# Spreading the projections, turns and squares of a 64-wide attention stage over three places of each head pair, and giving VectorE two of ScalarE's PSUM copies

## The edit

Every quad gets three places, A behind its first two scores, B behind PV and R, C behind its last two scores. Each QK step is now a half (two banks, q or k of one row tile), and the eight halves stand one to a place from quad 1 C to quad 4 A. The TURNs of the next block stand one to a place from quad 5 B to quad 7 C, so the last is no longer in quad 0. V stands at 0 B, twice at 0 C, and at 1 A. TURN_X and Y stand together at 1 B. VectorE copies the second bank of V and the turned q; ScalarE keeps the first bank of V and the turned k. In VectorE's order the SUMs of a place stand before its squares and norms.

```diff
@@ -3583,8 +3583,8 @@
         xn_ready, xT_filled, xT_ready = sem("xn_ready"), sem("xT_filled"), sem("xT_ready")
         qk_filled, qk_drained, qk_ready = sem("qk_filled"), sem("qk_drained"), sem("qk_ready")
         squared, sq_read = sem("squared"), sem("sq_read")
-        turn_filled, turn_drained = sem("turn_filled"), sem("turn_drained")
-        v_filled, v_drained = sem("v_filled"), sem("v_drained")
+        turn_filled, q_turned, k_turned = sem("turn_filled"), sem("q_turned"), sem("k_turned")
+        v_filled, v_low, v_high = sem("v_filled"), sem("v_low"), sem("v_high")
         s_filled, exp_done, r_done, z_ready = sem("s_filled"), sem("exp_done"), sem("r_done"), sem("z_ready")
         summed = sem("wide_summed")
         root_in, ln_done, root_out = sem("root_in"), sem("ln_done"), sem("root_out")
@@ -3602,57 +3602,75 @@
                  (scales[:, 0, :], A[w["qs"]].rearrange("(c a) o d -> c (a o d)", a=2)),
                  (scales[:, 1, :], A[w["ks"]].rearrange("(c a) o d -> c (a o d)", a=2)), (bo_t[:], rows(A[w["bo"]]))]
 
+        HALVES_AT = {(1, "C"): (0, 0), (2, "A"): (0, 1), (2, "B"): (1, 0), (2, "C"): (1, 1), (3, "A"): (2, 0),
+                     (3, "B"): (2, 1), (3, "C"): (3, 0), (4, "A"): (3, 1)}
+        NORMS_AT = {(2, "C"): 0, (3, "A"): 1, (3, "C"): 2, (4, "C"): 3}
+        TURNS_AT = {(5, "B"): 0, (5, "C"): 1, (6, "A"): 2, (6, "B"): 3, (6, "C"): 4, (7, "A"): 5, (7, "B"): 6, (7, "C"): 7}
+
+        def bench_steps(Q, place, prev, nxt):
+            if Q == 0 and place == "A" and not prev:
+                for c in range(FIRST_TURNS, C):
+                    yield "TURN", c, 0
+            if Q == 0 and place == "B":
+                yield "V", 0
+            if Q == 0 and place == "C":
+                yield "V", 1
+                yield "V", 2
+            if Q == 1 and place == "A":
+                yield "V", 3
+            if Q == 1 and place == "B":
+                if nxt:
+                    yield "TURN_X",
+                if prev:
+                    yield "Y",
+            if nxt and (Q, place) in HALVES_AT:
+                yield "QK", *HALVES_AT[Q, place]
+            if nxt and (Q, place) in TURNS_AT:
+                yield "TURN", TURNS_AT[Q, place], 1
+
+        def norm_steps(Q, place, nxt):
+            if nxt and (Q, place) in HALVES_AT:
+                t, i = HALVES_AT[Q, place]
+                yield "SQUARES", t, i
+                if i:
+                    yield "ROOT", t
+            if nxt and (Q, place) in NORMS_AT:
+                yield "LNEXP", NORMS_AT[Q, place]
+                yield "NORM", NORMS_AT[Q, place]
+
         def schedule(prev, nxt):
             yield "START",
             for Q in range(C):
                 pv = Q or prev
                 yield "S", 4 * Q
                 yield "S", 4 * Q + 1
-                if Q == 0 and not prev:
-                    for c in range(FIRST_TURNS, 4):
-                        yield "TURN", c, 0
-                if nxt and Q in (2, 3, 4, 5):
-                    yield "LNEXP", Q - 2
+                yield from bench_steps(Q, "A", prev, nxt)
                 yield "SUM", Q, 0
-                if nxt and Q in (2, 3, 4, 5):
-                    yield "NORM", Q - 2
+                yield from norm_steps(Q, "A", nxt)
                 if pv:
                     yield "PV", (Q - 1) % C
                     yield "R", (Q - 1) % C
+                yield from bench_steps(Q, "B", prev, nxt)
                 yield "S", 4 * Q + 2
                 yield "S", 4 * Q + 3
                 if pv:
                     yield "Z", (Q - 1) % C
+                yield from norm_steps(Q, "B", nxt)
+                yield from bench_steps(Q, "C", prev, nxt)
                 yield "SUM", Q, 1
                 yield "SUM", Q, 2
-                if Q == 0:
-                    if not prev:
-                        for c in range(4, C - 1):
-                            yield "TURN", c, 0
-                    for t in range(TPB):
-                        yield "V", t
-                    yield "TURN", C - 1, 0
-                    if nxt:
-                        yield "LN",
-                    if prev:
-                        yield "Y",
-                if nxt:
-                    if Q == 1:
-                        yield "TURN_X",
-                    if Q in (1, 2, 3, 4):
-                        yield "QK", Q - 1
-                        yield "SQUARES", Q - 1
-                        yield "ROOT", Q - 1
-                    for c in {5: (0, 1), 6: (2, 3, 4), 7: (5, 6)}.get(Q, ()):
-                        yield "TURN", c, 1
+                if nxt and Q == 0:
+                    yield "LN",
+                yield from norm_steps(Q, "C", nxt)
 
         def first_part():
             yield "START",
             yield "LN",
             yield "TURN_X",
             for t in range(TPB):
-                yield "QK", t
-                yield "SQUARES", t
+                for i in range(2):
+                    yield "QK", t, i
+                    yield "SQUARES", t, i
                 yield "ROOT", t
                 if t:
                     yield "LNEXP", t - 1
@@ -3734,10 +3752,11 @@
                 def do(b, step, *a):
                     n, o = b + 1, b - 1
                     if step == "START" and not at_start(b, -1):
-                        drained = b * (2 * C) + 2 * (C - 1) if not at_start(b, NB) else NB * (2 * C)
+                        drained = (b + 1) * C if not at_start(b, NB) else NB * C
                         if at_start(b, 0):
-                            drained = 2 * FIRST_TURNS
-                        user[0] = user[1] = (turn_drained, drained)
+                            drained = FIRST_TURNS
+                        user[0] = (q_turned, drained)
+                        user[1] = (k_turned, drained)
                     if step == "TURN_X":
                         pe.wait_ge(xn_ready, n + 1)
...
@@ -3746,11 +3765,11 @@
                         last.then_inc(xT_filled, 1)
                         user[0] = (xT_ready, n + 1)
                     if step == "QK":
-                        t = a[0]
+                        t, half = a
                         pe.wait_ge(xT_ready, n + 1)
-                        if at_start(b, -1) and t == 0:
+                        if at_start(b, -1) and t == 0 and half == 0:
                             pe.wait_ge(setup_act, 4)
-                        for j in range(4):
+                        for j in (2 * half, 2 * half + 1):
                             i = (4 * t + j) % 6 if at_start(b, -1) else j % 2
                             bench_free(i)
                             nc.tensor.matmul(qk_bank(b, 4 * t + j), xnT[:, t * P:(t + 1) * P],
@@ -3771,7 +3790,7 @@
                             bench_free(j)
                             nc.tensor.matmul(bench[:, j, :], xnT[:, t * P:(t + 1) * P],
                                              wT[:, 2, j * S:(j + 1) * S], start=True, stop=True).then_inc(v_filled, 1)
-                            user[j] = (v_drained, b * (2 * TPB) + (2 * t + j + 1))
+                            user[j] = ((v_low, v_high)[j], b * TPB + (t + 1))
                     if step == "TURN":
                         c, later = a
                         m = n if later else b
@@ -3782,12 +3801,13 @@
                                 last = nc.tensor.transpose(bench[:, i, t * P:(t + 1) * P],
                                                            qk[:, t, i, c * P:(c + 1) * P], ident[:])
                             last.then_inc(turn_filled, 1)
-                            user[i] = (turn_drained, m * (2 * C) + (2 * c + i + 1))
+                            user[i] = ((q_turned, k_turned)[i], m * C + (c + 1))
                     if step == "S":
                         u = a[0]
                         Q, kb = u // 4, u % 4
                         if kb == 0:
-                            pe.wait_ge(turn_drained, b * (2 * C) + 2 * (Q + 1))
+                            pe.wait_ge(q_turned, b * C + (Q + 1))
+                            pe.wait_ge(k_turned, b * C + (Q + 1))
                         if u >= 2 or not at_start(b, 0):
                             pe.wait_ge(exp_done, b * UNITS + (u - 1))
                         for hh in range(2):
@@ -3800,7 +3820,8 @@
                         c = b if Q < C - 1 else o
                         pe.wait_ge(exp_done, c * UNITS + 4 * (Q + 1))
                         if Q == 0:
-                            pe.wait_ge(v_drained, (c + 1) * (2 * TPB))
+                            pe.wait_ge(v_low, (c + 1) * TPB)
+                            pe.wait_ge(v_high, (c + 1) * TPB)
                         if not (at_start(c, 0) and Q == 0):
                             pe.wait_ge(z_ready, c * C + Q)
                         for kb in range(TPB):
@@ -3848,17 +3869,17 @@
                             act.wait_ge(v_filled, n * (2 * TPB))
                         nc.scalar.copy(xnT[:], bench[:, 0, :]).then_inc(xT_ready, 1)
```

(46 more changed lines are left out.)

## The computation

```python
q, k, v = heads(x @ Wq.T), heads(x @ Wk.T), heads(x @ Wv.T)   # 16 heads x 64
q = l2norm(q) * q_scale;  k = l2norm(k) * k_scale
attn = softmax((q @ k.T) * 64 ** -0.5)
x = x + (attn @ v).reshape(b, n, 1024) @ Wo.T + bo             # x was layer-normed before q, k, v
```

## The kernel as it stood

| | before |
|---|---|
| median of 3 executions | 5969.06 us (5959.76 to 5975.39) |
| profiled execution | 5992.94 us, span 5991.1 us |
| PE busy | 4914.4 us (82%) |
| VectorE (DVE) busy | 3606.2 us (60%) |
| ScalarE (ACT) busy | 3411.5 us (57%) |
| scores S, PE, L3795 | 509.8 us, x2048 |
| PV, PE, L3808 | 467.7 us, x2048 |
| exponentials, ACT, L3909 | 493.9 us, x512, 1016 ns each |
| SUM on DVE, L3966 | 313.6 us x256 and 156.8 us x128, 1225 ns each |

### Profiler output for the unedited kernel

How to read it: one execution, slowest core, us unless ns; L and a number is a source line. 1 busy time by engine, 2 the same in 40 slices (tenths; PEclk the granted TensorE clock), 3 DMA queues, 4 the chain that set the end, 5 groups by cost and what they waited for, 6 DMA issues and landing times. The chain is left out here.

```text
span 5991.1 us, 94073 instructions
## 1 busy us (share of the span) xinstructions
PE 4914.4 (82%) x29844; PEld 2497.7 (42%) x29844; DVE 3606.2 (60%) x7288; ACT 3411.5 (57%) x5484; POOL 1396.0 (23%) x1388
## 2 busy tenths in 40 slices
PE   6999679569899958848888568799999999999568
PEld 2222278424444438822222246343343343333345
DVE  5334453487777774347777661666666666665661
ACT  5999634435555534437888422656666666665322
POOL 1111045424344305522323066000000000000056
PEclk8999879779999969979999777899999999999777
DMA  3222121213323221132222212100000000000212
GB/s 81 63 63 63 39 56 40 68 53 96 94 87 89 88 52 40 39 82 62 51 62 63 67 35 42 45 1 0 0 0 0 0 0 0 0 0 0 66 35 44
DMA packets 227984, 264.36 MB, mean 44 GB/s; under 512 B 36842, under 2 KB 194378, under 8 KB 221320
## 3 DMA queue, kind: packets, MB, share of 16 engines
q1 hardware_dynamic: 184276, 194.33, 12.0%
q0 software_dynamic: 43392, 66.05, 6.0%
HBM read 163.33 MB, written 96.12 MB: 43 GB/s over the span
## 5 line engine op out<-in xcount | busy, mean ns | idle before, releaser
L3909 ACT ACTIVATE prob_wide<-slot_wide 128x1024 f32<-128x1024 f32 x512 | 493.9, 1016 | 150.7 <-PE slot_wide L3795 150.7
L2172 ACT ACTIVATE prob_decay<-slot_decay 128x640 f32<-128x640 f32 x512 | 358.8, 705 | 341.5 <-PE slot_decay L2019 340.3
L3258 POOL DMA_INDIRECT xg_choice_b<-xn_rows_choice_b,ids_choice_b x64 | 80.4, 1256 | 1999.3 <-DVE ids_choice_b L3533 1980.1
L996 ACT ACTIVATE prob_rms<-slot_rms 128x1024 f32<-128x1024 f32 x512 | 504.0, 1092 | 56.3 <-PE slot_rms L839 53.9
L2506 DVE TENSOR_TENSOR slot_decay<-slot_decay,dtab_decay 128x512 f32<-128x512 f32 (+3 forms) x1024 | 454.1, 493 | 126.5 <-PE slot_decay L1998 100.1
L996 ACT ACTIVATE prob_relative<-slot_relative 128x1024 f32<-128x1024 f32 x512 | 497.8, 1049 | 48.7 <-PE slot_relative L839 47.1
L3795 PE MATMUL slot_wide<-qT_wide,kT_wide 64*128 64x512 f32 x2048 | 509.8, 616 | 2.7 <-ACT prob_wide L3909 2.7
L1361 DVE TENSOR_TENSOR prob_relative<-prob_relative,rtab_relative 128x1024 f32<-128x1024 f32 (+1 forms) x256 | 394.8, 1548 | 131.0 <-ACT prob_relative L996 122.8
L3808 PE MATMUL obank_wide<-prob_wide,v_wide 128*64 128x512 f32 x2048 | 467.7, 599 | 1.8 <-DVE zT_wide L3980 1.8
L3966 DVE TENSOR_TENSOR sums_wide<-sums_wide,prob_wide 128x1024 f32<-128x1024 f32 x256 | 313.6, 1225 | 31.3 <-ACT prob_wide L3909 2.7
L3882 ACT ACTIVATE rinv_wide<-rbank_wide 128x512 f32<-128x512 f32 x128 | 76.4, 597 | 409.5 <-PE rbank_wide L3819 409.5
(11 more groups left out here) (861 smaller groups left out, 10480.0 us busy)
## 6 DMA issues: line engine op xcount, KB each, us to landing
scratch_decay<-parts_decay SPq DMA_DIRECT2D x192, 128.0 KB, 2.4
qst_decay<-scratch_decay SPq DMA_DIRECT2D x128, 128.0 KB
scratch_rms<-parts_rms SPq DMA_DIRECT2D x96, 128.0 KB, 2.4
kst_rms<-scratch_rms POOLq DMA_DIRECT2D x96, 128.0 KB, 5.5
kst_decay<-scratch_decay SPq DMA_DIRECT2D x192, 64.0 KB
kin_decay<-scratch_decay SPq DMA_DIRECT2D x192, 64.0 KB
scratch_relative<-parts_relative SPq DMA_DIRECT2D x96, 128.0 KB, 2.4
kst_relative<-scratch_relative POOLq DMA_DIRECT2D x96, 128.0 KB, 6.0
```

Of the source, the lines that this page charges most:

```text
L996: nc.scalar.activation(prob[:, Q % 2, p:G:2, at:at + m], slot[:, u % 3].rearrange("p (k c) -> p k c", k=2)[:, :, 0:m], ACT.Exp).then_inc(e ...
L2172: nc.scalar.activation(prob[:, Q % 2, j, 0:c1 - c0], slot[:, u % 3, c0:c1], ACT.Exp).then_inc(exp_done, 1)
L3909: nc.scalar.activation(prob[:, Q % 2, u % 4, :], slot[:, u % 2, :], ACT.Exp).then_inc(exp_done, 1)
```

## A guess before measuring

The prediction took TensorE to set the pace (busy 472.5 of 500 us): about 8 us a block removed, less about 1 and 0.4 us of new waits, net 6.5 to 7 over 15 blocks, about 101 us: 5868 us, between 5838 and 5900.

## Measured

The kernel needs nearly the same time, 0.43% more.

The changed kernel took 5993.43 us (median of 14 executions, 5979.1 to 6031.33) against 5968.61 us for the kernel before (14 executions, 5958.12 to 5990.6): ratio 1.0043, 95% interval 1.0026 to 1.0060. It is slower by about 25 us, where 101 us less had been forecast.

A forecast was written before the change was run, and what follows sets the result against it.

The forecast's parts named there:

- The wait for the turned input itself: Quad 1 B: TensorE waits about 1 us for the layer norm, since the output projection now comes after it.
- the sum: Per block in the 64-wide stage: about 8 us removed, less added waits, net 6.5 to 7 us over 15 blocks.
- The savings: Per block on TensorE: QK places, turned input, TURN and V together give back about 8 us.
- The four places with four QK banks: Four QK banks at one place take 4.34 us; four such places give back 0.6 to 0.8 each, about 2.8.
- The wait of 1.25 us for the turned input: TensorE's 1.25 us wait for the turned input disappears behind the output projection, which now fills it.
- the bank waits of TURN: Three or four TURN pairs wait 0.81 us for the copy of q, a third TURN less often: about 3.5 us.
- V, from which a few tenths were expected: Value projection: faster emptying of its banks gives a few tenths of a us a block.
- the 1.4 us of new waits: Added per block: about 1 us for the layer norm at quad 1 B, 0.4 us for the third V's bank.
- the bank of the third V: Third value projection of a block: an added wait of 0.4 us for its bank.
- The rival that was named: In-order VectorE falls behind, sums late at R in several quads, each block loses 1.5 us net: about 5992 us; slower 0.02.

## Review

### Why the prediction was wrong

**The cause.** The change makes the kernel slower because the copy of the last bank of the value projection (V) went to VectorE, where it stands behind the layer norm of the next block. The first PV of a block (probabilities times v) waits for that copy: TensorE is idle about 5.45 us in each of 15 blocks, and its clock falls to 0.50, so that this PV takes on average 5.99 us instead of 3.65. That is 5.45 + 2.34 = 7.8 us a block, against some 6.3 us that the rest of the change saves: a block went from 112.8 to 114.3 us, and 15 times 1.5 us is the 22 us by which the stage grew. With only this one copy given back to ScalarE the kernel took 5905.32 us, 0.9878 of the kernel before (0.9856 to 0.9900); with the copy left on VectorE and only the layer norm put behind it, 5907.21 us (0.9839 to 0.9917).

**The step that failed.** The prediction did ask what waits for the layer norm, and took the one reader that its data has: the turned input, behind PV in quad 1 (place B), with about 1 us of waiting. It did not ask what else stands behind the norm in VectorE's order, and put the wait at the first PV at nothing; it was 5.45 us. The fourth V stands in quad 1 just before that PV (place A); on ScalarE, where that copy had been, no layer norm exists, so its place in the schedule did no harm. Moving the copy to VectorE put 5.37 us of unrelated work (4124.07 to the copy's start at 4129.44) ahead of it, and for 4.7 us of that the bank was full. The wait for the turned input itself, which the prediction counted, is 0.90 us when the norm is put behind the copy, and nothing when the copy is on ScalarE. The Trainium skill has the rule in "PSUM — Partial Sum Buffer", section "Engine vs sequencer instructions": the queues of ScalarE and VectorE are strict first in, first out. By that rule the trace agrees: the copy's bank was ready at 4124.8, and the copy ran directly after the last piece of the norm.

**What was left out of the sum.** No term of the sum had a clock other than 1.00, since the steady blocks of the kernel before had shown no other. A wait of 5.45 us is enough to lose it: around one such wait the windows of the trace show 1.00, then 0.74, then 0.50 through most of PV, and 1.00 again 6 us after work resumed. With five useless matmuls in the wait, and the wait as long as it was, PV took 3.65 us in every block and the stage was 33.9 us shorter (1795.8 to 1761.9). So about a third of the 106.5 us that the misplaced copy cost the stage (1795.8 us, against 1689.3 with that copy given back to ScalarE) is the clock, and two thirds the wait. The Trainium skill, "TensorE: Matmul & The Clock Gate", section "What's actually happening", says that the throttled clock is the engine's default and that activity releases it; that run agrees.

**The savings.** They were argued in the main rightly and forecast too large. From row to row of TensorE a block saves about 7.7 us, where about 8 had been forecast. The four places with four QK banks took 4.34 us each, and as many banks now take 3.83: 2.0 in all, where 2.8 had been forecast, since two banks set between other work take 1.92 us and not 1.8. The wait of 1.25 us for the turned input is gone (1.4 from row to row), and so are the bank waits of TURN (the turning of q and k) and of the output projection (4.6, where 3.5 had been forecast for TURN). V, from which a few tenths were expected, takes 7.7 us instead of 7.3. Two new waits, 0.77 us (the first TURN, for the norm of q and k) and 0.35 us (scores, for an exponential, in quad 5), take about 1.2 back; the 1.4 us of new waits that the prediction did count (the turned input, the bank of the third V) did not come. With only the misplaced copy given back to ScalarE, PV still waits 0.72 us for it, a block is 107.1 us and the stage 84.2 us shorter than before (1689.3 against 1773.5): 5.7 us a block, where 6.5 to 7 and 101 us in all had been forecast.

**The rival that was named.** The prediction's way to a slower kernel, an overloaded VectorE with late sums, gave almost the right time, 5992 us, by luck: its reason does not hold. The sums are needed at R, the matmul that adds them up over the keys, and in the kernel after TensorE waited 0.0 us before R in the whole stage (busy us and mean ns of one, then idle us before):

```profile
L3840 PE MATMUL rbank_wide<-sums_wide,ones_wide 128*64 128x512 f32 x512 | 131.8, 592 | 0.0
```

In quads 2 and 3 and the first half of 4, its densest stretch, VectorE is busy 87% of the time and TensorE does not wait at all:

```profile
4036.00:4070.00 34.00, 34.00 (x120) 11.52 (x120) 29.65 (x36) 26.01 (x48) 0.00 (x0) 1.00 0.00 0
```

(The columns are the window, its length, the busy time of TensorE, its weight loads, VectorE, ScalarE and GpSimd, and the granted clock.) With all eight copies of the turned q given back to ScalarE the ratio to the kernel before was 1.0041, as it was with them on VectorE. What was late was one instruction and not the engine: its mean load, 70% after against 65% before (1047.6 and 976.1 us of the 1500 from 4000 to 5500), says nothing of that.

### What to carry to other kernels

When a copy moves from one in-order engine to another, write down for each of its readers what now stands ahead of it on the new engine, and above all the long chains that have nothing to do with it; the engine's busy share does not show this, and here one such place outweighed all that the better places had saved. Then put the chain behind the copy, or leave this one copy where it was. Price a new wait on TensorE of several microseconds with the slower clock behind it, not with the wait alone.

### What the runs showed of the hardware

- TensorE idle for 5.45 us lost its full clock, and the PV behind it took between 5.03 and 6.64 us in the steady blocks, instead of 3.65. In the steady blocks of the kernels without that wait TensorE idles up to 1.25 us at a time, and the granted clock stayed at 1.00 (in the kernel before over the whole of 4000 to 5500 us).
- With five useless matmuls (4.54 us of them) in a wait of the same length the granted clock stayed at 1.00.
- The time that the slow clock added differed from block to block in one and the same execution: two PVs one block apart took 6.39 and 5.38 us behind waits of 5.45 and 5.44 us.
